# A routed two-layer transformer block: the last group's expert outputs summed in DRAM by accumulating indirect DMAs

## What was changed

For the last group the kept result rows are multiplied by their token's weight when ScalarE copies them from PSUM, and each block of 128 rows is added by an indirect DMA with an add into one of two DRAM sums (the first block of each pair into sums0, the second into sums1), indexed by token. Each scattered row carries its token's number and its 16 weights behind its 512 16-bit values, so rows are 560 wide; 12 fills of xs_last and two of the sums run in stages 3 to 7. At the end both sums are loaded and added to x. A group's pairs now begin at unit 14 of their stage instead of 12, and the last stage has 20 pairs instead of 18. Scatters and gathers are spread to about one a slot. The diff, cut:

```diff
-            g = now if s % 2 == 0 or u >= 12 else behind
+            g = now if s % 2 == 0 or u >= 14 else behind
...
-    return SCATTER + (n // 4 * 3 if s < STEPS else n // 2)
+    return SCATTER + (n * 15 // 16 if s < STEPS else n)
...
-        y_dram = [nc.dram_tensor(f"y_rows{n}", [ROWS_G, D], F32, kind="Internal").ap() for n in range(GROUPS)]
+        y_dram = [nc.dram_tensor(f"y_rows{n}", [ROWS_G, D], F32, kind="Internal").ap() for n in range(LASTG)]
+        xs_last = nc.dram_tensor("xs_last", [ROWS_G, WIDE // 2], I32, kind="Internal").ap()
+        sums = [nc.dram_tensor(f"sums{n}", [LAST_ROWS + P, D], F32, kind="Internal").ap() for n in range(2)]
...
-                    sp.dma_start_transpose(xg[:, v.r % XGRING], xs_dram[v.g % 2][v.pair * 2 * P:(v.pair + 1) * 2 * P, :]).then_inc(
-                        xg_loaded[v.r % XGRING], 16)
+                    rows = slice(v.pair * 2 * P, (v.pair + 1) * 2 * P)
+                    src = xs_dram[v.g % 2][rows, :] if v.g < LASTG else xs_last[rows, 0:D].bitcast(F16)
+                    sp.dma_start_transpose(xg[:, v.r % XGRING], src).then_inc(xg_loaded[v.r % XGRING], 16)
+                v = began(T, 1)
+                if v and v.routed and v.g == LASTG:
+                    if v.pair >= META:
+                        for b in range(2):
+                            sp.wait_ge(summed[b], 16 * (v.pair - META + 1))
+                    src = xs_last[v.pair * 2 * P:(v.pair + 1) * 2 * P, D:D + 1 + E].rearrange("(b p) c -> p b c", p=P)
+                    sp.dma_start(meta[:, v.pair % META], src).then_inc(meta_loaded[v.pair % META], 16)
...
+                if 3 <= s <= 6 and i % 18 == 10:
+                    m, rows = (s - 3) * 3 + i // 18, ROWS_G // PIECES
+                    if m == 0:
+                        sp.wait_ge(empty_ready, 3)
+                    sp.dma_start(xs_last[m * rows:(m + 1) * rows].rearrange("(n p) c -> p n c", p=P),
+                                 empty[:, :].unsqueeze(1).to_broadcast([P, rows // P, WIDE // 2])).then_inc(last_filled, 16)
+                if s == 7 and i in (10, 28):
+                    zeros = empty[:, 0:D].bitcast(F32).unsqueeze(1).to_broadcast([P, CHUNKS + 1, D])
+                    sp.dma_start(sums[(10, 28).index(i)].rearrange("(n p) c -> p n c", p=P), zeros).then_inc(last_filled, 16)
...
-            for c in range(CHUNKS):
-                sp.wait_ge(added, (GROUPS - 1) * CHUNKS + c + 1)
-                sp.dma_start(ov[2 * GROUPS - 2 + c // NT][:, c % NT], x[:, c // NT, c % NT]).then_inc(final_stored, 16)
+            sp.wait_ge(added, LASTG * CHUNKS)
+            for b in range(2):
+                sp.wait_ge(summed[b], 16 * NPAIR)
+            for q in range(4):
+                for b in range(2):
+                    rows = sums[b][2 * q * P:2 * (q + 1) * P].rearrange("(n p) c -> p n c", p=P)
+                    sp.dma_start(part[b][:, 2 * q:2 * q + 2], rows).then_inc(part_loaded[q], 16)
+            for q in range(4):
+                sp.wait_ge(added, LASTG * CHUNKS + q + 1)
+                tile_rows = x[:, q // 2, 2 * (q % 2):2 * (q % 2) + 2]
+                sp.dma_start(ov[2 * LASTG + q // 2][:, 2 * (q % 2):2 * (q % 2) + 2], tile_rows).then_inc(final_stored, 16)
...
+                for b in range(2):
+                    v = began(T, STORE + b)
+                    if v and v.routed and v.g == LASTG:
+                        pool.wait_ge(y_kept, v.kept)
+                        if v.pair:
+                            pool.wait_ge(summed[b], 16 * v.pair)
+                        else:
+                            pool.wait_ge(last_filled, 16 * (PIECES + 2))
+                        keep_pace(i, s)
+                        pool.indirect_dma_start(sums[b], bass.IndirectOffsetOnAxis(ap=token_ids(v, b), axis=0),
+                                                y_rows(v)[:, b * D:(b + 1) * D], None, compute_op=ALU.add).then_inc(summed[b], 16)
...
+                        dst, src = (xs_last, xs_words[c // NT][:, c % NT]) if g == LASTG else (xs_dram[g % 2], xs[:, c // NT, c % NT, 0:2 * D])
+                        pool.indirect_dma_start(dst, bass.IndirectOffsetOnAxis(ap=slot_i[:, g % 3, c, k:k + 1], axis=0),
+                                                src, None).then_inc(scattered, 16)
+                for lag in range(TOPK):
+                    due = chunk_due(i, s, lambda g: lag)
+                    if not due or due[0] == 0 and lag > 1:
+                        continue
                     g, c, n = due
-                    if c == 0:
+                    if c == 0 and lag == 0:
...
-                    gather(n)
+                    gather(n, [lag] if g else [2 * lag, 2 * lag + 1])
...
-            for m, count in enumerate(group_stored(GROUPS - 1)):
-                pool.wait_ge(y_stored[m], count)
-            for c in range(CHUNKS):
-                gather((GROUPS - 1) * CHUNKS + c)
...
-                if v and v.late:
+                if v and v.late and v.g < LASTG:
                     act.wait_ge(y_kept, v.kept)
                     store_rows(act, v)
                 v = began(T, KEEP)
@@ -1252,9 +1326,22 @@
                         act.wait_ge(rho_part, STEPS * SETS)
                     before = [w for w in UNITS if w.late and w.n < v.n and w.n % 4 == v.n % 4]
                     if before:
-                        act.wait_ge(y_stored[4 + v.n % 4], before[-1].stored)
+                        old = before[-1]
+                        if old.g < LASTG:
+                            act.wait_ge(y_stored[4 + v.n % 4], old.stored)
+                        else:
+                            for b in range(2):
+                                act.wait_ge(summed[b], 16 * (old.pair + 1))
                     act.wait_ge(y_ps, v.y_ps[1])
-                    act.copy(y_rows(v), psY[:, v.bank % 2]).then_inc(y_kept, 1)
+                    if v.g < LASTG:
+                        act.copy(y_rows(v), psY[:, v.bank % 2]).then_inc(y_kept, 1)
+                    else:
+                        act.wait_ge(w_ready, v.pair + 1)
+                        for b in range(2):
+                            cols = slice(b * D, (b + 1) * D)
+                            last = act.activation(y_rows(v)[:, cols], psY[:, v.bank % 2, cols], ACT.Copy,
+                                                  scale=wrow[:, v.pair % META, b:b + 1])
+                        last.then_inc(y_kept, 1)
...
+                v = began(T, LOW + 1)
+                if v and v.routed and v.g == LASTG:
+                    n = v.pair % META
+                    dve.wait_ge(meta_loaded[n], 16 * (v.pair // META + 1))
+                    if v.pair:
+                        dve.wait_ge(w_ready, v.pair)
+                    if v.pair >= META:
+                        dve.wait_ge(y_kept, OF_R[v.r - META].kept)
+                    for b in range(2):
+                        block_at = 2 * v.pair + b
+                        last = dve.scalar_tensor_tensor(out=wsel[:, b], in0=iota[:, 0:E], scalar=owner_all[:, block_at:block_at + 1],
+                                                        in1=rows_gw(v, b), op0=ALU.is_equal, op1=ALU.mult)
+                    sw.link(last)
+                    dve.tensor_reduce(wrow[:, n], wsel[:, :, :], AX, ALU.add).then_inc(w_ready, 1)
...
-            for c in range(CHUNKS):
-                n = (GROUPS - 1) * CHUNKS + c
-                dve.wait_ge(rows_got[buffer(n)], 16 * (gathers_before(n) + TOPK))
-                add_rows(x[:, c // NT, c % NT], rows_ring[buffer(n)], GROUPS - 1, c).then_inc(added, 1)
+            for q in range(4):
+                dve.wait_ge(part_loaded[q], 32)
+                mine = x[:, q // 2, 2 * (q % 2):2 * (q % 2) + 2]
+                ad.link(dve.tensor_tensor(mine, mine, part[0][:, 2 * q:2 * q + 2], ALU.add))
+                dve.tensor_tensor(mine, mine, part[1][:, 2 * q:2 * q + 2], ALU.add).then_inc(added, 1)
```

More of the change, by code:

```diff
@@ L78 @@
 GROUPS = STEPS // 2
+LASTG = GROUPS - 1
 CHUNKS = 2 * NT
@@ L82 @@
 ROWS_G = BLOCKS * P
+WIDE = 560
+ID, GW = 2 * D, 2 * D + 2
+LAST_ROWS = CHUNKS * P
+META = 4
 WORDS = NPAIR
@@ L89 @@
 LAST = STEPS + 2
-FINAL = 12
+FINAL = 18
 SILU, PROD, HIGH, LOW, DOWN, ADD, KEEP, STORE = 1, 2, 3, 5, 8, 9, 10, 11
@@ L140, in plan @@
                 units.append(Unit(len(units), s * SLOTS + 3 * u, False, tile=s - 2, e=E + j // 2, f=j % 2))
-        for u in range(18 if s > STEPS else 16):
+        for u in range(18 + 2 * (s == LAST) if s > STEPS else 16):
             if 6 <= u < 10 and s < LAST:
@@ L175, in plan @@
             freed += [(False, y_used - 1), (False, y_used)]
-        if v.routed:
+        if v.routed and v.g < LASTG:
             stored[4 * v.late + n % 4] += 16
@@ L184 @@
 UNITS, FREED = plan()
+assert all(v.late for v in UNITS if v.routed and v.g == LASTG)
 FIRST_LATE = min(v.n for v in UNITS if v.at >= LATE)
@@ L327, in build @@
         tanh_tiles = sb("tanh_tiles", [P, HRING, 4, TOK])
-        xs = sb("xs", [P, 2, NT, 2 * D], F16)
```

(75 more changed lines are left out.)

## The computation

```
x = x + tanh(g_ffn[1]) * moe(layernorm(x))
moe: each token chooses 4 of 16 experts, with weights tw (their sum is 2.5)
     combine = (one_hot(topk_idx, E) * tw[..., None]).sum(1)
     h = x @ gate_w[e];  u = x @ up_w[e];  y = (silu(h) * u) @ down_w[e]
     routed = sum over e of y[e] * combine[:, e]
     out = routed + shared experts
```

## The kernel as it stood

| | before |
|---|---|
| median of 3 runs | 1563.83 us (1559.2 to 1564.79) |
| the profiled execution's own time / span | 1563.17 us / 1561.3 us |
| mean granted TensorE clock | 0.923 |
| TensorE busy | 1293.7 us, 83% |
| ScalarE busy | 1082.1 us, 69% |
| VectorE busy | 973.9 us, 62% |
| GpSimd busy | 529.0 us, 34% |
| DMA moved | 202.55 MB, mean 130 GB/s |

### Its profile

One profiled execution on the slowest core, in us unless ns is written; L12 is line 12 of the kernel. 1 busy time (PEld: TensorE's weight loads), 2 busy tenths in 40 slices (PEclk: granted clock), 3 DMA queues, 4 the chain that ended last, 5 costly groups with the idle time before them and its releaser, 6 DMA issues.

```text
span 1561.3 us, 34625 instructions
## 1 busy us (share of the span) xinstructions
PE 1293.7 (83%) x11876; PEld 759.0 (49%) x11876; DVE 973.9 (62%) x2365; ACT 1082.1 (69%) x1781; POOL 529.0 (34%) x505
## 2 busy tenths in 40 slices
PE   6776776877688999997999899989998897979960
PEld 2211331342235554754566555645576576767750
DVE  7995567537853775389646884687448868323423
ACT  4999886976596799877888898876994352323320
POOL 1100121031463221414642445337526342704316
PEclk8868996998699999999999999989999998999995
DMA  7664403310022343344534554444347645669954
GB/s 212 220 202 118 99 1 81 95 55 27 31 98 71 87 123 102 83 116 116 160 96 117 143 171 120 138 103 143 109 116 197 175 108 137 211 179 260 280 169 120
DMA packets 228148, 202.55 MB, mean 130 GB/s; under 512 B 117099, under 2 KB 185875, under 8 KB 227987
## 3 DMA queue, kind: packets, MB, share of 16 engines
q1 hardware_dynamic: 203731, 155.24, 37.3%
q0 software_dynamic: 12288, 33.57, 6.6%
q10 hardware_dynamic: 11968, 11.54, 2.2%
HBM read 107.49 MB, written 67.63 MB: 112 GB/s over the span
## 4 chain that ended last, share of the span: by engine, by line
PE 44%; DVE 24%; ACT 19%; issue 6%; POOL 4%; DMA 2%; SPq 0%; POOLq 0%; DVEq 0%; ACTq 0%
ACT tanh_tiles L1217 16%; PE psF L989 7%; PE psE L835 6%; PE psE L837 5%; PE psE L836 4%; PE psY L835 3%; PE psY L836 2%; PE psY L837 2%; PE psF L841 2%; DVE stats L1394 2%; PE psF L835 2%; POOL work L821 2%; DVE xn L1420 1%; PE psF L836 1%; PE psF L1156 1%
## 5 line engine op out<-in xcount | busy, mean ns | idle before, releaser
L1217 ACT ACTIVATE tanh_tiles<-feat,text_bias 128x512 f32<-128x512 f32 x1232 | 774.6, 713 | 65.9 <-DVE feat L1590 58.4
L989 PE MATMUL psF<-tanh_tiles,wslide 128*32 128x512 f32 x2464 | 375.9, 667 | 58.4 <-ACT tanh_tiles L1217 58.0
L1236 ACT CAST hid<-tile 128x512 f16<-128x512 f32 x128 | 78.7, 615 | 141.6 <-DVE tile L1619 141.4
L768 POOL TENSOR_TENSOR hid<-tile,hid 128x512 f16<-128x512 f32 x76 | 88.4, 1163 | 250.7 <-ACT hid L1236 250.3
L821 POOL TENSOR_TENSOR work<-work 128x512 f16<-128x512 f32 (+1 forms) x80 | 95.5, 1197 | 222.1 <-DVE work L1756 222.1
L1619 DVE TENSOR_TENSOR tile<-tile,psE 128x512 f32<-128x512 f32 x128 | 87.5, 684 | 131.6 <-PE psE L837 79.6
L835 PE MATMUL psY<-down,hid 128*128 128x256 f16 x512 | 142.4, 278 | 26.7 <-issue 11.1
L792 POOL DMA_INDIRECT xs_rows<-xs,slot_i x128 | 126.7, 990 | 99.7 <-DVE slot_i L1544 35.2
L989 PEld LDWEIGHTS psF<-tanh_tiles,wslide 128*32 128x32 f32 x2464 | 54.2, 113 | 201.3 <-ACT tanh_tiles L1217 154.8
L835 PE MATMUL psE<-xg,gate_hi 128*128 128x128 f16 x768 | 141.7, 220 | 7.0 <-issue 6.1
L835 PE MATMUL psE<-xg,up_hi 128*128 128x128 f16 x768 | 146.4, 219 | 1.4 <-ACT tile L1244 1.3
(11 more groups left out here) (302 smaller groups left out, 2903.0 us busy)
## 6 DMA issues: line engine op xcount, KB each, us to landing
down<-down_split SPq DMA_DIRECT2D x208, 256.0 KB, 2.9
y_rows<-hid SPq DMA_DIRECT2D x52, 256.0 KB, 2.5
xs_rows<-peakT SPq DMA_DIRECT2D x24, 512.0 KB, 6.7
y_rows<-tanh_tiles ACTq DMA_DIRECT2D x44, 256.0 KB, 2.6
down_split<-hid SPq DMA_DIRECT2D x18, 256.0 KB, 3.3
xscan<-in_x SPq DMA_DIRECT2D x8, 512.0 KB, 5.6
x<-in_x SPq DMA_DIRECT2D x8, 512.0 KB, 6.1
w_lin<-w_split SPq DMA_DIRECT2D x15, 256.0 KB, 3.1
```

The costliest lines, as they stand in the source:

```text
L768: pool.tensor_tensor(hid_lo[:, n], tile[:, v.n % 2], hid_hi[:, n], ALU.subtract).then_inc(glo_done, 1)
L989: last = pe.matmul(psF[32 * j:32 * j + 32, RHO, :], wslide[:, c, 31 - g:63 - g], tanh_tiles[:, st.at(SETS, 2 * g + c) % HRING, j], start=g ...
L1217: act.activation(tanh_tiles[:, n % HRING, j], feat[:, c], ACT.Tanh, bias=text_bias[:, c, col:col + 1]).then_inc(h_ready, 1)
L1236: act.copy(hid_hi[:, n], tile[:, v.n % 2]).then_inc(ghi_done, 1)
```

## Timing with the edit

The kernel now needs 1.1% more time.

| | before | changed |
|---|---|---|
| median | 1562.72 us (10 runs) | 1579.02 us (9 runs, 1573.29 to 1583.16) |
| ratio to before | | 1.0106 (95% interval 1.0087 to 1.0124) |
| the profiled execution's own time / span | 1563.17 / 1561.3 us | 1580.63 / 1578.9 us |
| mean granted TensorE clock | 0.923 | 0.924 |
| GpSimd busy | 529.0 us | 577.5 us |

A forecast was written before the change was run, and what follows sets the result against it. The prediction held that after the last pair everything hangs on GpSimd, whose load beside the last group would be about its capacity. It summed 1563.8 - 30 - 7 + 8 = 1535 us, 8 times in 10 between 1517 and 1565.

The forecast's parts named there:

- The end: From the last kept pair to the kernel's end: 19 us instead of 49 us, so 30 us less.
- The eight loads: Loads of 256 KB each after the last scatters, 2 MB in all: about 8 us at 270 GB/s.
- The bubble ahead of the last group: TensorE's 8.5 us wait behind the last group's first transposed load, queued for scatters: most goes, 7 us less.
- The cost of the adds: While the last group runs, two read-and-add scatters replace each 256 KB store, beside 32 gathers on GpSimd: 6 us charged.
- the wider rows and the fills: Wider rows, fills and smaller scaled copies: 2 us charged.
- The way to end slower: Accumulating scatters landing in 8 us, not 4, stretch the 24 pairs: 72 us more against 37 gained, 1599 us; slower 0.11.

## Looking back

### Why the prediction was wrong

The time was forecast at 1535 us, and 1579 us were measured. The cause: during the last group's 24 pairs, 48 indirect DMAs with an add, at 1.6 us of GpSimd each and 0.3 us behind it, join the 32 gathers of the group before. That is 134 us of GpSimd's time, and waits, most of them for earlier adds to land, make it 159 us. So these pairs take 149.8 us instead of 115.6 us, 34 us more, while the end of the kernel becomes only 24 us shorter and the last group starts 7 us later. With the 48 adds made plain writes, everything else unchanged, the kernel took 1550.2 us: the adding costs 28.8 us.

Point by point:

- **The end, forecast as 30 us shorter (19 instead of 49 us).** It became 23.6 us shorter, 25.8 us long. The mechanism was right. The size missed the backlog: the forecast let the last two adds start right behind the last copy out of PSUM, but GpSimd was behind, and the last add started 8.8 us after that copy did. The eight loads, forecast at 8 us, ran from 1565.70 to 1573.37 us.

- **The bubble ahead of the last group (TensorE's wait of 8.5 us), forecast as 7 us gained "at the same work in all".** This step failed in its sign. The wait went, but with the schedule part alone in the kernel before, the kernel was 5.5 us slower (1568.79 against 1563.25 us). Two more pairs now stand in the last stage and take about 5.3 us each there, 10.6 us, more than the 8.5 us that went. They came out of stage 3, which has a tanh scan. The fourth tile's routing came 3.3 us earlier for it in the profiled execution (679.00 against 682.30 us), which is no sure gain: six other kernels with this schedule lie between 677.8 and 683.8 us there. Between the routing of the fifth and of the sixth tile the kernel then took 161.5 us instead of 157.3 us, and the changed kernel 165.5 us. At the routing of the last tile the schedule alone was 3.3 us behind (1303.08 against 1299.76 us), and 10.6 - 8.5 + 3.3 makes 5.4 us. Between the fifth and the sixth tile GpSimd waited longer for VectorE's sums of the first group's gathered rows (8.0 us with the schedule alone and 11.3 us in the changed kernel, instead of 4.0 us), but that the spreading of the gathers over more slots is the cause was not isolated.

- **The cost of the adds, charged at 6 us (with 2 us more for the wider rows and the fills).** This is the step that failed by most: the adding costs 28.8 us. The forecast priced a scatter with an add at a gather's 1.25 us, by which the 80 indirect DMAs need 100 us, and called GpSimd about full. At 1.9 us an add GpSimd needs 134 us, against the 115.6 us in which the 24 pairs ran before. With a memset of 0.6 us before each plain write, which gives GpSimd back most of an add's issue and leaves the DMA engines the work of plain writes, the kernel took 1562.0 us instead of 1550.2 us. So the issue alone is about half of the 28.8 us (an estimate). The other half belongs to the add in some other way. In the 100 us from 1400 us the software queue held 39.7% of the DMA engines' time for 7.1 MB with adds and 28.7% for 8.7 MB with plain writes, but that this is the other half was not isolated. The DMA engines had room left: their share was 0.95 in the changed kernel and 1.09 with the same adds once the waits below were opened.

- **The way to end slower, forecast as adds that land in 8 us instead of 4 and cost 72 us.** The right kind of danger with the wrong number: adds landed in 5.1 us by the median, plain writes in 4.7 us. Waiting for the landing still costs. With four sums instead of two, so that an add waits for the landing two pairs back, the kernel took 1567.4 us, 11.6 us less, and GpSimd's waits between the first add and the last fell from 25 to 10 us. With the ring of token numbers and weights 16 deep as well, they fell to 1 us, and the whole slowdown of 16 us was gone (1559.1 us), with every add still issued. So 19.9 of the 28.8 us came back without taking an add away. This share and that of the issue overlap and do not add up: a shorter issue also shortens what later adds wait behind. That ring alone gave 4.7 us, at the edge of the spread.

The Trainium skill, page "DMA: Bandwidth & Descriptors", section "Rules for kernel authors", says why these waits cannot just be dropped: an accumulating DMA reads its destination and writes it later, and another's write in between is lost, so one waits for the earlier one's semaphore. The kernel's waits follow that, and no run here drops one; the runs show only the price, 11.6 us for two sums instead of four. The same page, section "SWDGE vs HWDGE vs iDMA", says that only a DMA issued by GpSimd can accumulate. By that rule the adds cannot go to ScalarE's queue, where the stores that they replace cost GpSimd nothing; here all 48 stand in GpSimd's rows, at 1591 ns by the median.

### What to carry to other kernels

When work is moved from the end of a kernel under a running pipeline, cost the engine that will carry it over the whole pipeline and not only over the end: here GpSimd had 32 gathers beside 24 pairs, and 48 adds made it 134 us of issue for a pipeline of 116 us. Work that is issued in order behind a wait for its own landing needs several destinations in turn: four sums instead of two gave 11.6 us. Price an operation by a row of its own kind; a gather's 1.25 us says little of an add's 1.9 us. A long wait in an in-order queue (65.6 us here, worth about 5 us when taken away) may be a symptom: ask which engine it waits for, and whether that one has a gap.

### What the runs showed of the hardware

- An indirect DMA of 128 rows of 1 KB holds GpSimd for 0.99 us as a plain write and 1.59 us with an add into DRAM (medians of 48 each), with 0.3 us to the next one in both cases.
- Its landing hardly differs beside the same kernel: 4.7 us plain, 5.1 us with the add (medians).
- A memset of 128x600 16-bit values took 0.62 us on GpSimd and started right at the end of an indirect DMA, without the 0.3 us gap that another indirect DMA has there.
- With adds the DMA engines were as occupied as before (share 0.95) and moved 198 GB/s instead of 252 GB/s. This is no limit: with the same adds and the waits for landings opened they showed a share of 1.09 and moved 232 GB/s.
- TensorE's granted clock in the stretch from 1404 to 1507 us was 1.00 before (2.4 GHz throughout) and 0.92 in the changed kernel (partly at the lower level, 1.2 GHz), where the engine idled between pairs: 78.41 of 103 us busy instead of 94.05.
